# The 5x5 value convolution of an attention phase: twenty taps on TensorE in four column groups, five on VectorE

## The chip, the cores and the metric

The kernel runs on one core of a Trainium2 chip. The metric is the device time of one execution in microseconds, the median of a few runs; lower is better.

## The reference, cut to what matters

Four layers follow one another. Only the first is touched by the change; it works on 16 images of 128 channels and 56 x 56 pixels, in windows of 8 x 8 pixels (7 x 7 windows):

```python
x = x + dwconv3x3(x)                        # position
y = layernorm(x); q, k, v = y @ qkv_w + qkv_b
idx = top_k(mean_q @ mean_k.T, 4)           # for each window, 4 windows to attend to
o = softmax(q_window @ k[idx].T * SCALE) @ v[idx]      # 4 heads of 32 channels
o = (o + dwconv5x5(v) + lepe_b) @ wo_w + wo_b          # dwconv5x5: the value convolution
x = x + o
x = x + gelu(layernorm(x) @ mlp_w1 + b1) @ mlp_w2 + b2
```

`dwconv5x5` is depthwise: each channel has its own 25 taps and is not mixed with others.

## The kernel before

`attention_phase` keeps channels on the 128 partitions and works on one image at a time; the 56 rows of an image are seven chunks (`CPX` = 8 x 56 = 448 pixels), one for each row of windows. Everything is float32. Each engine has a program written out by hand, and counting semaphores (`S[...]`) tie them together; an engine takes its instructions strictly in the written order.

**Windows.** For each image `windows(b)` goes through 7 rows r of 7 windows v, written out as `row(...)`, with a loop over rows 1 to 4 (two passes of two rows). For window n TensorE does, in this order: `scores(n)`, which must wait for the exponentials of n-1 (`exp`) and for the keys that GpSimd gathered (`sel`); `weigh_values(n-2)`; `turn_values(n)`; `turn_probs(n-1)`; then fillers, which belong to no window: taps of the value convolution for chunk r+1 (`lepe`, v = 1 to 6), two to three taps of the position convolution of the next image (`conv`, v = 0 and 1), and the two means of its layernorm (`mean` at v = 3, `var` at v = 6). VectorE takes the maxima (`score_max`), adds finished outputs (`outputs`), does its own taps (`tap`), the reciprocal (`invert`), and pieces of the next image (`position`, `residual`, `norm`, `deviation`, `window_sums`). ScalarE does `copy_probs(n-1)`, `exponent(n)`, `turned_values(n)`, `normalise(n)`, and for the next image `log_var` and `deviate` at v = 1, `affine` at v = 4, `square` at v = 5. GpSimd copies the four chosen windows of keys and values for each window (`kvsel`, L957).

**The value convolution.** The values lie with a border of two in `vpad` (60 x 60). For each chunk nine taps are matmuls of 448 columns with a diagonal 128 x 128 matrix (`diag5`), and 16 are VectorE instructions (`DVE_TAPS`), each a whole chunk. In the last row VectorE does 10, TensorE six more (`lepe_last`) for VectorE to add (`rest_of_taps`).

**Tail.** After the windows of image b come out-projection, second layernorm and MLP (`tail`), mixed with the projections of image b+1. Between the last two `mlp_out` TensorE does the nine taps of chunk 0 of the next image (`first_lepe`). The last step on VectorE is `finish`. `x1` holds the image after the position convolution, `x2` the image after attention, and `std2` is laid over `x1`. At the end of its pass GpSimd copies the next image from `x1n` to `x1` chunk by chunk (`moved`, L968), as `z` of that chunk is done, and goes on to the next image's windows.

SyncE issues the loads and stores of whole images (`serve`).

Of the kernel before, what the change touches and what calls it, by code (L numbers as in the profile page):

```python
# [799 lines left out]
DVE_TAPS = 16  # L800
LAST_TAPS = 10
# [6 lines left out]
def attention_phase(nc, B, x_d, w, out_img):  # L808
    with ExitStack() as ctx:
# [3 lines left out]
        sem = lambda name: ctx.enter_context(cleared_semaphore(nc, "at_" + name))  # L813

# [6 lines left out]
        diag5 = sb("diag5", [C, 25, C])  # L821
# [9 lines left out]
        x2 = sb("x2", [C, HW])  # L831
# [32 lines left out]
                 "top topidx issue sel issue_pe q qc qrow s vt vtc nb exp rec pn pt ptc pv oc lepe lepe2 qb wo x2 mean2 dev2 sq2 var2 std2 rn2 z "  # L864
# [21 lines left out]
        def std2(c):  # L886
            return x1[:, ck(c)]
# [4 lines left out]
        def ck(c):  # L892
            return slice(c * CPX, (c + 1) * CPX)
# [3 lines left out]
        @block.sync  # L897
        def _(sp):
            for dst, src in ((ident, w["ident"]), (mean_of, w["mean_of"]), (vec, w["vec0"]), (taps3, w["taps3"]), (taps5, w["taps5"]),
                             (wqkv, w["wqkv"]), (wo, w["wo"]), (w1, w["w1"]), (w2, w["w2"])):  # L900
                sp.dma_start(dst[:], src).then_inc(S["const"], 16)
            def load(b):
                sp.dma_start(padded[:].rearrange("c h w -> c (h w)"), x_d[bass.ds(b, 1)].rearrange("o c n -> (o c) n")).then_inc(S["load"], 16)

            def choice(b):
                sp.wait_ge(S["topidx"], at(b + 1))
                sp.wait_ge(S["sel"], at(NW * b))
                sp.dma_start(chosen[:].rearrange("o (w k) -> o w k", k=TOPK), top_at[:, 0:TOPK]).then_inc(S["chosen"], 16)

            def store(b):  # L910
                sp.wait_ge(S["fin"], at(NCK * (b + 1)))
                sp.dma_start(out_img[bass.ds(b, 1)].rearrange("o c n -> (o c) n"), z[:]).then_inc(S["stored"], 16)

            def serve(b, more):
                if more:
                    sp.wait_ge(S["x1"], at(NCK * (b + 2)))
                    load(b + 2)
# [6 lines left out]
            choice(0)  # L924
            if B > 2:
                with sp.Fori(0, B - 2) as b:
                    serve(b, True)
            serve(B - 2, False)
            store(B - 1)
            sp.wait_ge(S["stored"], 16 * B + START)  # L930

        @block.gpsimd
        def _(pool):
# [38 lines left out]
        def _(pe):  # L972
            for n in ("conv mean var kv qkm logit q s vt pt pv lepe lepe2 wo mean2 var2 m1 m2".split()):
                pe.sem_inc(S[n], START)
            pe.wait_ge(S["diag"], 34)
            pe.wait_ge(S["const"], 144)
# [91 lines left out]
            def lepe(b, r, taps, first=False):  # L1068

                for k in taps:  # L1070
                    if k == DVE_TAPS and not first:

                        pe.wait_ge(S["tapped"], at(DVE_TAPS * (NCK * b + r - 1) + 1))
                    mm = pe.matmul(bank[7][:, 0:CPX], diag5[:, k, :], vpad[:, bass.ds(r * WIN + k // 5, WIN), k % 5:k % 5 + W],  # L1074
                                   start=(k == DVE_TAPS), stop=(k == 24))
                    if k == 24:
                        mm.then_inc(S["lepe"], 1)

            def lepe_last(b, taps):

                for k in taps:
                    if k == LAST_TAPS:

                        pe.wait_ge(S["tapped"], at(DVE_TAPS * (NCK * (b + 1) - 1) + 1))
                    mm = pe.matmul(bank[7][:, 0:CPX], diag5[:, k, :], vpad[:, (NCK - 1) * WIN + k // 5:NCK * WIN + k // 5, k % 5:k % 5 + W],
                                   start=(k == LAST_TAPS), stop=(k == DVE_TAPS - 1))
                    if k == DVE_TAPS - 1:
                        mm.then_inc(S["lepe2"], 1)
# [8 lines left out]
            def mean2(b, c):  # L1097
                pe.wait_ge(S["x2"], at(NCK * b + c + 1))
                if c >= 1:
                    pe.wait_ge(S["dev2"], at(NCK * b + c))  # L1100
                pe.matmul(bank[2][:, 0:CPX], mean_of[:], x2[:, ck(c)], start=True, stop=True).then_inc(S["mean2"], 1)
# [34 lines left out]
            def first_lepe(b):  # L1136
                pe.wait_ge(S["vpad"], at(NCK * (b + 1)))
                pe.wait_ge(S["topidx"], at(b + 1))
                pe.sem_inc(S["issue_pe"], 1)
                lepe(b, 0, range(DVE_TAPS, 25), first=True)  # L1140

            def windows(b, more):
                def row(r, odd, first, last):
                    for v in range(NWIN):
# [9 lines left out]
                        if last and 1 <= v < NWIN - 1:  # L1154
                            taps = DVE_TAPS - LAST_TAPS
                            lepe_last(b, range(LAST_TAPS + taps * (v - 1) // (NWIN - 2), LAST_TAPS + taps * v // (NWIN - 2)))
                        if not last and v >= 1:
                            taps = 25 - DVE_TAPS
                            lepe(b, r + 1, range(DVE_TAPS + taps * (v - 1) // (NWIN - 1), DVE_TAPS + taps * v // (NWIN - 1)))
# [55 lines left out]
        def _(dve):  # L1215
            for n in ("posed tapped x1 dev rn vpad ysum qkmc lcopy top topidx nb rec oc x2 dev2 rn2 z fin".split()):
                dve.sem_inc(S[n], START)
            dve.wait_ge(S["const"], 144)
            for k in range(9):
                dve.tensor_scalar(diag3[:, k, :], ident[:], taps3[:, k:k + 1], None, ALU.mult).then_inc(S["diag"], 1)  # L1220
            for k in range(25):
                dve.tensor_scalar(diag5[:, k, :], ident[:], taps5[:, k:k + 1], None, ALU.mult).then_inc(S["diag"], 1)  # L1222
# [87 lines left out]
            def tap(b, r, k, v):  # L1310

                if k == 0:
                    dve.wait_ge(S["lepe"], at(NCK * b + r + 1))
                else:
                    dve.wait_ge(S["tapped"], at(DVE_TAPS * (NCK * b + r) + k))
                    if v >= 2:
                        dve.wait_ge(S["oc"], at(NW * b + NWIN * r + v - 1))
                start = bank[7][:, 0:CPX].rearrange("c (r w) -> c r w", w=W) if k == 0 else sums(r)
                dve.scalar_tensor_tensor(out=sums(r), in0=vpad[:, bass.ds(r * WIN + k // 5, WIN), k % 5:k % 5 + W],  # L1319
                                         scalar=taps5[:, k:k + 1], in1=start, op0=ALU.mult, op1=ALU.add).then_inc(S["tapped"], 1)  # L1320

            def rest_of_taps(b, r):

                dve.wait_ge(S["lepe2"], at(b + 1))
                dve.wait_ge(S["tapped"], at(DVE_TAPS * (NCK * b + r) + LAST_TAPS))
                dve.wait_ge(S["oc"], at(NW * b + NWIN * r + NWIN - 2))
                dve.tensor_tensor(sums(r), sums(r), bank[7][:, 0:CPX].rearrange("c (r w) -> c r w", w=W), ALU.add)\
                   .then_inc(S["tapped"], DVE_TAPS - LAST_TAPS)

            def residual2(b, c):  # L1330
                dve.wait_ge(S["wo"], at(NCK * b + c + 1))
                dve.wait_ge(S["moved"], at(NCK * b + c + 1))
                dve.sem_inc(S["issue"], 1)
                dve.scalar_tensor_tensor(out=x2[:, ck(c)], in0=bank[c % 2][:, 0:CPX], scalar=V["wo_b"], in1=x1[:, ck(c)],
                                         op0=ALU.add, op1=ALU.add).then_inc(S["x2"], 1)

            def deviation2(b, c):
                dve.wait_ge(S["mean2"], at(NCK * b + c + 1))
                dve.sem_inc(S["issue"], 1)
                dve.tensor_tensor(z[:, ck(c)], x2[:, ck(c)], bank[2][:, 0:CPX], ALU.subtract).then_inc(S["dev2"], 1)  # L1340
# [8 lines left out]
            def finish(b, c):  # L1349
                dve.wait_ge(S["m2"], at(NCK * b + c + 1))  # L1350
                dve.scalar_tensor_tensor(out=z[:, ck(c)], in0=bank[2 + c % 2][:, 0:CPX], scalar=V["mlp_b2"], in1=x2[:, ck(c)],  # L1351
                                         op0=ALU.add, op1=ALU.add).then_inc(S["fin"], 1)

            def windows(b, more):
                def row(r, odd, first, last):
                    for v in range(NWIN):
                        n = b * NW + r * NWIN + v
                        score_max(n, buf(odd, v))
                        taps = LAST_TAPS if last else DVE_TAPS
                        done, end = share(taps, v), share(taps, v + 1)  # L1360
# [23 lines left out]
                    if last:  # L1384
                        rest_of_taps(b, r)
# [45 lines left out]
        def _(act):  # L1431
# [4 lines left out]
            act.wait_ge(S["const"], 144)  # L1436
# [583 lines left out]

def lay_out(i):
# [11 lines left out]
    def block_diagonal(a):  # L2033
# [14 lines left out]
        "taps5": L0["lepe_w"].reshape(C, 25),  # L2048
        "wqkv": L0["qkv_w"], "wo": L0["wo_w"], "w1": L0["mlp_w1"],
# [29 lines left out]
```

## Time and profile before

| | |
|---|---|
| median of 3 runs | 10367.54 us (10364.58 to 10372.51) |
| the profiled execution | 10362.51 us |
| its span, first to last instruction | 10360.9 us |
| attention phase within the span | 0 to about 4660 us |
| one image in it | about 283 us, of them 195 us windows, 88 us tail |
| busy share of the span | TensorE 78%, VectorE 67%, ScalarE 47%, GpSimd 46% |

The remainder of the span is the other three layers, which the change leaves as they are. A busy share is an average over stages with different limits; starts and gaps within one window say more. The end of a matmul is modelled in the profile, so the distance between starts is the better measure.

### The profile page before, as it was taken

What the parts mean: (1) busy time and instruction counts of PE and PEld (TensorE: products, weight loads), DVE (VectorE), ACT (ScalarE), POOL (GpSimd) and SP (SyncE); (2) the same over time, 40 slices, a digit from 0 to 9 for tenths busy, and PEclk for the clock granted to TensorE, in tenths of its full rate; (3) what the DMA queues carried; (4) which work ended last, traced back from release to release, by engine and by line L of the source; (5) the groups of instructions that cost most, each with busy time, mean ns of one, the idle gap of its engine ahead of it and who ended that gap; (6) DMA issues with size and microseconds to landing.
All of it is one profiled execution on the core that took longest, in us unless ns stands there. A gap on an engine that the chain in (4) does not pass through costs nothing. (4 is left out here: it accounts for less than half of the span.)

```text
span 10360.9 us, 196491 instructions
## 1 busy us (share of the span) xinstructions
PE 8035.1 (78%) x50752; PEld 4914.9 (47%) x50752; DVE 6953.0 (67%) x15735; ACT 4840.9 (47%) x11167; POOL 4806.1 (46%) x6816
## 2 busy tenths in 40 slices
PE   6888889898888988875666777777677777766783
PEld 3444444444444444433455555555555555554331
DVE  4666666666666666654677777777777777774664
ACT  4666676666666666662223233322333233322445
POOL 1222222222222222224777777777777777772000
PEclk8999999999999999996788888888888888877886
DMA  0000000000000000005777777777777777773105
GB/s 17 14 15 15 8 15 15 15 15 8 15 15 15 15 15 15 2 17 177 235 240 242 240 240 245 241 234 242 242 240 239 240 238 243 238 217 111 68 0 198
DMA packets 373935, 1256.89 MB, mean 121 GB/s; under 512 B 69400, under 2 KB 70936, under 8 KB 358424
## 3 DMA queue, kind: packets, MB, share of 16 engines
q0 software_dynamic: 284672, 950.76, 31.4%
q1 hardware_dynamic: 85640, 267.50, 6.8%
q10 hardware_dynamic: 2448, 25.69, 0.7%
q8 instruction: 404, 6.62, 0.3%
q14 instruction: 771, 6.32, 0.2%
HBM read 1057.55 MB, written 186.12 MB: 120 GB/s over the span
## 5 line engine op out<-in xcount | busy, mean ns | idle before, releaser
L286 POOL DMA_INDIRECT sa_got<-scratch_table,sa_idx x3456 | 3481.2, 1007 | 1158.5 <-issue 978.1
L957 POOL COPY at_kvsel<-at_kv 128x128 f32 x3136 | 1159.7, 370 | 2430.7 <-PE at_bank L1043 1245.1
L361 DVE SCALAR_TENSOR_TENSOR sa_got<-sa_got,sa_frac 128x256 f32<-128x256 f32 x3456 | 1468.5, 479 | 881.4 <-DMA sa_got<-scratch_table,sa_idx 807.9
L533 PE MATMUL sa_p_turn<-sa_ident,sa_smp 128*128 128x128 f32 x3536 | 724.7, 323 | 1068.3 <-DVE sa_smp L367 1021.2
L689 ACT ACTIVATE sa_samp<-sa_p_turn 128x384 f32<-128x384 f32 (+1 forms) x1200 | 578.6, 486 | 2004.7 <-PE sa_p_turn L533 2003.0
L1319 DVE SCALAR_TENSOR_TENSOR at_oimg<-at_vpad,at_taps,at_oimg (+1 forms) x1584 | 1107.6, 699 | 156.6 <-DVE at_oimg L1307 67.6
L533 PEld LDWEIGHTS sa_p_turn<-sa_ident,sa_smp 128*128 128x128 f32 x3536 | 478.9, 165 | 1288.9 <-issue 1270.1
L367 DVE SCALAR_TENSOR_TENSOR sa_smp<-sa_got,sa_frac 128x128 f32<-128x128 f32 x3456 | 1012.4, 348 | 40.9
L541 PE MATMUL sa_p_conv<-sa_samp,sa_wdcn 128*128 128x256 f32 x3744 | 971.3, 411 | 9.5 <-ACT sa_img L697 9.5
L1074 PE MATMUL at_bank<-at_vpad,at_diag 128*128 (+1 forms) x2016 | 876.1, 549 | 2.3 <-DVE at_vpad L1267 2.3
L1487 ACT ACTIVATE at_prob<-at_scores,at_nmax 128x256 f32<-128x256 f32 x1568 | 725.5, 470 | 269.6 <-DVE at_nmax L1291 268.3
L541 PEld LDWEIGHTS sa_p_conv<-sa_samp,sa_wdcn 128*128 128x128 f32 x3744 | 755.0, 217 | 119.2 <-ACT sa_img L697 13.8
L1036 PE MATMUL at_scores<-at_kvsel,at_qrow 32*64 32x256 f32 x6272 | 522.5, 397 | 300.6 <-issue 261.6
L1495 ACT ACTIVATE at_prob<-at_prob,at_inv 128x256 f32<-128x256 f32 x1568 | 712.2, 501 | 45.1 <-issue 10.2
L1506 ACT ACTIVATE at_probT<-at_bank 128x512 f32<-128x512 f32 x784 | 467.1, 596 | 502.1 <-PE at_bank L1052 491.0
L1291 DVE TENSOR_REDUCE at_nmax<-at_scores 128x2 f32<-128x512 f32 x784 | 534.8, 682 | 96.1 <-issue 71.0
L1036 PEld LDWEIGHTS at_scores<-at_kvsel,at_qrow 32*64 32x64 f32 x6272 | 179.4, 130 | 836.0 <-issue 835.8
L1052 PE MATMUL at_bank<-at_ident,at_prob 128*128 128x128 f32 x3136 | 479.8, 276 | 26.0 <-ACT at_prob L1495 25.0
L985 PE MATMUL at_bank<-at_padded,at_diag 128*128 (+1 forms) x1120 | 472.1, 553 | 15.1 <-DVE at_diag L1222 15.1
L1798 PE MATMUL qu_bank<-qu_padded,qu_diag_w 128*128 128x448 bf16 x2016 | 400.5, 359 | 73.6 <-DVE qu_padded L1855 43.5
L1351 DVE SCALAR_TENSOR_TENSOR at_z<-at_bank,at_vec,at_x 128x448 f32<-128x448 f32 x112 | 76.6, 684 | 552.0 <-PE at_bank L1133 552.0
L968 POOL COPY at_x<-at_x1n 128x448 f32<-128x448 f32 x105 | 61.1, 582 | 826.0 <-DVE at_z L1347 826.0
(228 smaller groups left out, 14477.2 us busy)
## 6 DMA issues: line engine op xcount, KB each, us to landing
scratch_table<-sa_trow SPq DMA_DIRECT2D x416, 256.0 KB, 5.0
sa_got<-scratch_table,sa_idx POOLq DMA_INDIRECT x3456
at_padded<-in_x_pad SPq DMA_DIRECT2D x16, 1682.0 KB, 7.1
scratch_after<-at_z SPq DMA_DIRECT2D x16, 1568.0 KB, 5.6
sa_shared<-scratch_after SPq DMA_DIRECT2D x16, 1568.0 KB, 10.0
sa_xin<-scratch_after SPq DMA_DIRECT2D x64, 392.0 KB, 6.0
scratch_after<-sa_img ACTq DMA_DIRECT2D x16, 1568.0 KB, 7.8
qu_xin<-scratch_after SPq DMA_DIRECT2D x16, 1568.0 KB, 6.5
```

The lines of the kernel that those rows point to most:

```text
L286: pool.indirect_dma_start(out=got[rows, slot, k, :], out_offset=None, in_=tables[j][:, :], in_offset=bass.IndirectOffsetOnAxis(ap=cells[ro ...
L361: last = dve.scalar_tensor_tensor(out=got[rows, slot, k, 0:2 * C], in0=got[rows, slot, k, 2 * C:4 * C], scalar=parts(tap)[:, 0:1], in1=got ...
L367: last = dve.scalar_tensor_tensor(out=smp[rows, g, k, :], in0=got[rows, slot, k, C:2 * C], scalar=parts(tap)[:, 1:2], in1=got[rows, slot, ...
L533: last = pe.transpose(p_turn[(j + t + g) % 2][:, k * TP:k * TP + m], smp[0:m, g, k, :], ident[0:m, 0:m])
L541: last = pe.matmul(p_conv[:, 0:width], wdcn[:, k, :], samp[:, (j + c) % 2, k, 0:width], start=(k == 0), stop=(k == 8))
L689: act.activation(to, src, ACT.Copy).then_inc(S["copied"], 1)
L957: copy = pool.tensor_copy(kvsel[:, buf(odd, v), :, k, :], kv[:, bass.ds(src, 1), :, :].rearrange("c o t p -> c (o t) p"))
L1036: last = pe.matmul(p_scores[h % 2 * WPX:(h % 2 + 1) * WPX, h // 2, 0:TOPK * WPX], qrow[p, odd, v, :], kvsel[p, i, 0, :, :].rearrange("c k ...
L1074: mm = pe.matmul(bank[7][:, 0:CPX], diag5[:, k, :], vpad[:, bass.ds(r * WIN + k // 5, WIN), k % 5:k % 5 + W], start=(k == DVE_TAPS), stop= ...
L1319: dve.scalar_tensor_tensor(out=sums(r), in0=vpad[:, bass.ds(r * WIN + k // 5, WIN), k % 5:k % 5 + W], scalar=taps5[:, k:k + 1], in1=start, ...
L1487: last = act.activation(prob[:, i, g, :], p_scores[:, g, 0:TOPK * WPX], ACT.Exp, bias=nmax[:, i, g:g + 1], accum_out=tot[:, i, g:g + 1])
L1495: last = act.activation(prob[:, i, g, :], prob[:, i, g, :], ACT.Copy, scale=inv[:, i, g:g + 1])
```

## The change

- `diag5` and its 25 set-up instructions are gone. `packed` (128 x 4 x 5 x 32, loaded from the host) holds, for each group g of 32 channels and each tap row k, a 128 x 32 matrix: its 128 rows are four shifts (tap columns 0 to 3) of the 32 channels, its 32 columns the channels.
- `v4` holds for a chunk, twice over, the same layout of the data: partition block s of 32 has the values of the 32 channels of group g, shifted by s pixels. It is filled by DMA: `store_values` writes `vpad` to DRAM (`v_img`) once an image, and `load_values` reads it back in four DMAs for each chunk.
- `lepe` does five rounds for a chunk, k = 0 to 4. A round is four matmuls of 448 columns, 128 x 32 each, one for each group, into the four 32-partition blocks of the same bank. Rounds stand at v = 2 to 6, one each. They wait for `v4` and, at k = 0, for `tapped`.
- VectorE does five taps for every chunk (tap column 4), at most one in a window, all ahead of `invert`. `lepe_last` and `rest_of_taps` are gone.
- `x2` is gone: `residual2` adds into `x1`, and `std2` is laid over `oimg`. So GpSimd's `moved` copies wait for `fin` in place of `z`.
- Marker increments (`issue`) stand behind more waits.

```diff
-DVE_TAPS = 16
-LAST_TAPS = 10
+SHIFTS = 4
+DVE_TAPS = 5
...
         def std2(c):
-            return x1[:, ck(c)]
+            return oimg[:, ck(c)]
...
+            def store_values(b, first=False):
+                sp.wait_ge(S["vpad"], at(NCK * (b + 1)))
...
+                sp.dma_start(v_img[:], vpad[:].rearrange("c h w -> c (h w)")).then_inc(S["vstored"], 16)
+            def load_values(b, r, first=False):
+                if r == 0:
+                    sp.wait_ge(S["vstored"], 16 * b + 16)
...
+                sp.wait_ge(S["lepe"], at(NCK * b + max(0, r - 1)))
...
+                for k in range(SHIFTS):
+                    sp.dma_start(v4[32 * k:32 * k + 32, r % 2, :, 0:V4_USED],
+                                 v_img.rearrange("(g c) n -> c g n", g=SHIFTS)[:, :, r * WIN * WP + k:r * WIN * WP + k + V4_USED]).then_inc(S["v4"], 16)
             def serve(b, more):
+                for r in range(1, NWIN):
+                    load_values(b, r)
                 if more:
                     sp.wait_ge(S["x1"], at(NCK * (b + 2)))
                     load(b + 2)
                 choice(b + 1)
+                store_values(b + 1)
+                load_values(b + 1, 0)
                 store(b)
...
                 for c in range(NCK):
-                    pool.wait_ge(S["z"], at(NCK * b + c + 1))
+                    pool.wait_ge(S["fin"], at(NCK * b + c + 1))
                     pool.wait_ge(S["x1"], at(NCK * (b + 1) + c + 1))
...
+            def lepe(b, r, odd, rounds):
+                for k in rounds:
+                    if k == 0:
+                        pe.wait_ge(S["v4"], 64 * (NCK * b + r) + 64)
+                        pe.wait_ge(S["tapped"], at(DVE_TAPS * (NCK * b + r - 1) + 1))
...
+                    for g in range(SHIFTS):
+                        last = pe.matmul(bank[7][32 * g:32 * g + 32, 0:CPX], packed[:, g, k, :],
+                                         v4[:, odd, g, :].rearrange("c (h w) -> c h w", w=WP)[:, k:k + WIN, 0:W], start=(k == 0), stop=(k == 4))
...
-                lepe(b, 0, range(DVE_TAPS, 25), first=True)
+                lepe(b, 0, 0, range(5))
...
-                        if last and 1 <= v < NWIN - 1:
-                            taps = DVE_TAPS - LAST_TAPS
-                            lepe_last(b, ...)
-                        if not last and v >= 1:
-                            taps = 25 - DVE_TAPS
-                            lepe(b, r + 1, ...)
+                        if not last and v >= 2:
+                            lepe(b, r + 1, 1 - odd, [v - 2])
...
-                        tap(b, r, done, v)
+                        for k in range(done, end):
+                            tap(b, r, k, v)
                         invert(n, buf(odd, v))
-                        for k in range(done + 1, end):
-                            tap(b, r, k, v)
```

## Rows read from the trace of the kernel before

**Rows 1.** The page, costliest groups: busy us, mean ns, idle before.

```profile
L1319 DVE SCALAR_TENSOR_TENSOR at_oimg<-at_vpad,at_taps,at_oimg (+1 forms) x1584 | 1107.6, 699 | 156.6 <-DVE at_oimg L1307 67.6
```

**Rows 2.** Busy us (instructions) of PE, PEld, DVE, ACT, POOL in windows, tail; clock; DMA.

```profile
1010.40:1205.50 195.10, 174.53 (x1689) 93.33 (x1688) 153.85 (x308) 150.32 (x424) 70.77 (x188) 0.99 0.05 19
1205.50:1293.60 88.10, 77.55 (x193) 37.13 (x192) 27.06 (x50) 39.09 (x68) 6.42 (x15) 0.94 0.01 1
```

**Rows 3.** Timeline of TensorE, one window of the last image: start us, us.

```profile
4501.69 0.66 PE L1036 MATMUL at_scores<-at_kvsel,at_qrow 32*64 32x256 f32 x8 [0.20 <-issue]
4502.28 0.45 PE L1064 MATMUL at_bank<-at_probT,at_vT 128*32 128x64 f32 x16
...
4502.93 0.60 PE L1052 MATMUL at_bank<-at_ident,at_prob 128*128 128x128 f32 x4
4503.37 0.93 PE L1074 MATMUL at_bank<-at_vpad,at_diag 128*128 x2
4505.18 0.66 PE L1036 MATMUL at_scores<-at_kvsel,at_qrow 32*64 32x256 f32 x8 [0.88 <-issue]
```

**Rows 4.** Timeline of ScalarE in the same window.

```profile
4503.57 0.60 ACT L1506 ACTIVATE at_probT<-at_bank 128x512 f32<-128x512 f32 x1 [0.76 <-PE at_bank L1052]
```

**Rows 5.** Timeline of TensorE, window v = 0 of row 4 of one image.

```profile
1123.03 0.66 PE L1036 MATMUL at_scores<-at_kvsel,at_qrow 32*64 32x256 f32 x8
...
1124.72 2.42 PE L985 MATMUL at_bank<-at_padded,at_diag 128*128 x6
1127.07 0.66 PE L1036 MATMUL at_scores<-at_kvsel,at_qrow 32*64 32x256 f32 x8
```

**Rows 6.** Timeline of ScalarE in row 3 of the same image.

```profile
1104.80 0.61 ACT L1448 ACTIVATE at_std<-at_bank,at_eps 128x448 f32<-128x448 f32 x1
...
1114.38 0.47 ACT L1487 ACTIVATE at_prob<-at_scores,at_nmax 128x256 f32<-128x256 f32 x1 [0.50 <-DVE at_nmax L1291]
```

**Rows 7.** Timeline of TensorE: first scores of rows 1, 2, 3, 5, 6.

```profile
1039.31 0.45 PE L1036 MATMUL at_scores<-at_kvsel,at_qrow 32*64 32x256 f32 x4
...
1066.31 0.45 PE L1036 MATMUL at_scores<-at_kvsel,at_qrow 32*64 32x256 f32 x4
...
1094.18 0.66 PE L1036 MATMUL at_scores<-at_kvsel,at_qrow 32*64 32x256 f32 x8 [0.69 <-POOL at_kvsel L957]
...
1150.15 0.66 PE L1036 MATMUL at_scores<-at_kvsel,at_qrow 32*64 32x256 f32 x8
...
1176.64 0.45 PE L1036 MATMUL at_scores<-at_kvsel,at_qrow 32*64 32x256 f32 x4
```

**Rows 8.** Timeline of VectorE, its first maximum of row 3.

```profile
1097.70 0.69 DVE L1291 TENSOR_REDUCE at_nmax<-at_scores 128x2 f32<-128x512 f32 x1 [2.56 <-issue]
```

**Rows 9.** Timeline of TensorE from `first_lepe` into the next image's windows.

```profile
1284.45 6.99 PE L1074 MATMUL at_bank<-at_vpad,at_diag 128*128 128x448 f32 x18
...
1293.62 0.66 PE L1036 MATMUL at_scores<-at_kvsel,at_qrow 32*64 32x256 f32 x8
...
1298.81 0.99 PE L1036 MATMUL at_scores<-at_kvsel,at_qrow 32*64 32x256 f32 x8 [1.76 <-issue]
...
1304.48 0.66 PE L1036 MATMUL at_scores<-at_kvsel,at_qrow 32*64 32x256 f32 x8
```

**Rows 10.** Timeline of VectorE there: last `finish`, first maximum.

```profile
1293.73 0.68 DVE L1351 SCALAR_TENSOR_TENSOR at_z<-at_bank,at_vec,at_x 128x448 f32<-128x448 f32 x1 [8.40 <-PE at_bank L1133]
1296.89 0.69 DVE L1291 TENSOR_REDUCE at_nmax<-at_scores 128x2 f32<-128x512 f32 x1 [2.48 <-issue]
```

**Rows 11.** Timeline of GpSimd: last `moved` copy, fourth copy of window 0.

```profile
1254.90 0.56 POOL L968 COPY at_x<-at_x1n 128x448 f32<-128x448 f32 x1 [0.49 <-DVE at_z L1347]
...
1260.64 0.29 POOL L957 COPY at_kvsel<-at_kv 128x128 f32 x1 [0.37 <-issue]
```

**Rows 12.** Timeline of TensorE at the start of the tail, first projections.

```profile
1209.71 4.81 PE L1014 MATMUL at_bank<-at_y,at_wqkv 128*128 128x448 f32 x6
```

**Rows 13.** The page, DMA issues: KB each, median us to landing.

```profile
at_padded<-in_x_pad SPq DMA_DIRECT2D x16, 1682.0 KB, 7.1
```

More of the change, by code:

```diff
@@ L799 @@
 LOG_AND_EXP = "natural_log_exp_and_others"
-DVE_TAPS = 16
-LAST_TAPS = 10
+SHIFTS = 4
+DVE_TAPS = 5
+WP = W + 4
+V4 = 12 * WP
+V4_USED = 11 * WP + W
 DVE_TAPS3 = 4
@@ L820, in attention_phase @@
         diag3 = sb("diag3", [C, 9, C])
-        diag5 = sb("diag5", [C, 25, C])
+        packed = sb("packed", [C, SHIFTS, 5, 32])
+        v4 = sb("v4", [C, 2, SHIFTS, V4])
         wqkv = sb("wqkv", [C, 3 * C])
@@ L899, in _ @@
             for dst, src in ((ident, w["ident"]), (mean_of, w["mean_of"]), (vec, w["vec0"]), (taps3, w["taps3"]), (taps5, w["taps5"]),
+                             (packed, w["taps5_packed"]),
                              (wqkv, w["wqkv"]), (wo, w["wo"]), (w1, w["w1"]), (w2, w["w2"])):
@@ L906, in choice @@
                 sp.wait_ge(S["topidx"], at(b + 1))
+                sp.sem_inc(S["issue"], 1)
                 sp.wait_ge(S["sel"], at(NW * b))
+                sp.sem_inc(S["issue"], 1)
                 sp.dma_start(chosen[:].rearrange("o (w k) -> o w k", k=TOPK), top_at[:, 0:TOPK]).then_inc(S["chosen"], 16)
@@ L924, in _ @@
             choice(0)
+            store_values(0, first=True)
+            load_values(0, 0, first=True)
             if B > 2:
@@ L928, in _ @@
             serve(B - 2, False)
+            for r in range(1, NWIN):
+                load_values(B - 1, r)
             store(B - 1)
@@ L972, in _ @@
         def _(pe):
-            for n in ("conv mean var kv qkm logit q s vt pt pv lepe lepe2 wo mean2 var2 m1 m2".split()):
+            for n in ("conv mean var kv qkm logit q s vt pt pv lepe wo mean2 var2 m1 m2".split()):
                 pe.sem_inc(S[n], START)
-            pe.wait_ge(S["diag"], 34)
-            pe.wait_ge(S["const"], 144)
+            pe.wait_ge(S["diag"], 9)
+            pe.wait_ge(S["const"], 160)
             def conv(b, c, taps):
@@ L1066, in weigh_values @@
                 last.then_inc(S["pv"], 1)
-            def lepe(b, r, taps, first=False):
-                for k in taps:
-                    if k == DVE_TAPS and not first:
+            def lepe(b, r, odd, rounds):
+                for k in rounds:
+                    if k == 0:
+                        pe.wait_ge(S["v4"], 64 * (NCK * b + r) + 64)
                         pe.wait_ge(S["tapped"], at(DVE_TAPS * (NCK * b + r - 1) + 1))
[L1074 to L1088, printed above, removed]
+                        pe.sem_inc(S["issue_pe"], 1)
+                    for g in range(SHIFTS):
+                        last = pe.matmul(bank[7][32 * g:32 * g + 32, 0:CPX], packed[:, g, k, :],
+                                         v4[:, odd, g, :].rearrange("c (h w) -> c h w", w=WP)[:, k:k + WIN, 0:W], start=(k == 0), stop=(k == 4))
+                    if k == 4:
+                        last.then_inc(S["lepe"], 1)
             def out_proj(b, c):
@@ L1100, in mean2 @@
                     pe.wait_ge(S["dev2"], at(NCK * b + c))
-                pe.matmul(bank[2][:, 0:CPX], mean_of[:], x2[:, ck(c)], start=True, stop=True).then_inc(S["mean2"], 1)
+                pe.matmul(bank[2][:, 0:CPX], mean_of[:], x1[:, ck(c)], start=True, stop=True).then_inc(S["mean2"], 1)
             def var2(b, c):
@@ L1315, in tap @@
                     dve.wait_ge(S["tapped"], at(DVE_TAPS * (NCK * b + r) + k))
-                    if v >= 2:
-                        dve.wait_ge(S["oc"], at(NW * b + NWIN * r + v - 1))
+                    dve.wait_ge(S["oc"], at(NW * b + NWIN * r + v - 1))
+                dve.sem_inc(S["issue"], 1)
                 start = bank[7][:, 0:CPX].rearrange("c (r w) -> c r w", w=W) if k == 0 else sums(r)
[L1319 to L1328, printed above, removed]
+                dve.scalar_tensor_tensor(out=sums(r), in0=vpad[:, bass.ds(r * WIN + k, WIN), 4:4 + W],
+                                         scalar=taps5[:, 5 * k + 4:5 * k + 5], in1=start, op0=ALU.mult, op1=ALU.add).then_inc(S["tapped"], 1)
             def residual2(b, c):
@@ L1333, in residual2 @@
                 dve.sem_inc(S["issue"], 1)
-                dve.scalar_tensor_tensor(out=x2[:, ck(c)], in0=bank[c % 2][:, 0:CPX], scalar=V["wo_b"], in1=x1[:, ck(c)],
+                dve.scalar_tensor_tensor(out=x1[:, ck(c)], in0=bank[c % 2][:, 0:CPX], scalar=V["wo_b"], in1=x1[:, ck(c)],
                                          op0=ALU.add, op1=ALU.add).then_inc(S["x2"], 1)
@@ L1358, in row @@
                         score_max(n, buf(odd, v))
-                        taps = LAST_TAPS if last else DVE_TAPS
-                        done, end = share(taps, v), share(taps, v + 1)
+                        done, end = share(DVE_TAPS, v), share(DVE_TAPS, v + 1)
                         if v >= 2:
@@ L2018, in program, with packed_taps @@
     quantised_phase(nc, B, after2, peak, d, out)
+def packed_taps(taps):
+    import numpy as np
+    whole = np.zeros((SHIFTS, 32, SHIFTS, 5, 32), np.float32)
+    n = np.arange(32)
+    for k in range(SHIFTS):
+        for g in range(SHIFTS):
+            whole[k, n, g, :, n] = taps[32 * g:32 * g + 32, 0, :, k]
+    return whole.reshape(C, SHIFTS, 5, 32)
 def lay_out(i):
```

30 lines of the change are left out of this document (18 added, 12 removed).

## The prediction

> **What bounds the kernel now.** I read the page first, for size: the 16 taps of VectorE are its largest group, 1107.6 us at 0.70 us each [rows 1]. That looks like the prize, but busy time is a price only on an engine that sets the pace. So next the busy time by stretch of one image: in the 195 us of windows TensorE is busy 175 us, VectorE 154, ScalarE 150; in the 88 us of the tail TensorE 78, VectorE 27 [rows 2]. No engine is full in the windows, so what counts is the order within a window, which the timelines show.
>
> In the last image, which carries no work for a next one, scores start at 4501.69 and again at 4505.18: 3.49 us, though TensorE idles 0.88 us [rows 3]. The loop that closes there: the transposes of the probabilities end 1.84 us after the scores started (4502.93 + 0.60), ScalarE, which had waited 0.76 us for them, copies them and then does the exponentials, and the next scores wait for these [rows 3, 4]. VectorE has no part in that loop as long as its maximum is early. This 3.49 us is the floor of a window, and the change moves nothing in it.
>
> Fillers of TensorE have room from 1.68 us (4503.37) to 3.49 us, so 1.8 us are free. A tap costs 0.75 us: six instructions, three taps, go from 1124.72 to the next scores at 1127.07. Three do not fit: that window takes 4.04 us [rows 5]. Before, three taps' worth of filler stands at v = 0, 1 and 6. Elsewhere VectorE stretches a window: ScalarE's exponential waits 0.50 us for a maximum that stood behind taps [rows 6]. Rows of windows thus take 27.0, 27.9, 28.9, 27.1 and 26.5 us (rows 1 to 5; 1039.31, 1066.31, 1094.18, 1123.03, 1150.15, 1176.64) [rows 5, 7], against 7 x 3.49 = 24.4.
>
> **A round of the new convolution.** The trace has no 128 x 32 matmul of 448 columns, but it has both neighbours. `weigh_values` uses the same tile form, 128 x 32 in four column groups, each with its own moving data: 16 instructions in 0.45 us, where two instructions of one 448-column tap take 0.75 us, so 64 columns cost 0.053 us each and 16 in a row would be 0.86 us before the last drains. `scores` issues four tiles once each, as a round does: 8 instructions of 256 columns take 0.59 us to the next start, where eight in a row would be 1.7 us [rows 3, 5]. So the tiles overlap nearly fully. Bounds: full overlap 0.75 us a round, none 3.0 us. I take 0.75 plus 0.1 on each side for the switch of form (the 0.59 less 2 x 0.213 is 0.16), by the nearer row.
> The Trainium skill, TensorE: Matmul & The Clock Gate, Part 3, gives 3.07 times for four tiles of 512 columns packed by rows; by it a round would be an estimated 0.97 us, and the total some 16 us more. Its page TensorEngine Tiling (Array Packing), Key Properties, says that a change of tiling mode drains TensorE, which speaks against ten more switches a row; the trace's gaps agree at about 0.1 us each.
>
> **Windows.** By window: v = 0 keeps three `conv` taps, 4.04. v = 1 has two, 1.5 us, and fits: 3.49, was 4.04. v = 2, 4, 5 have one round, 3.49. v = 3 and 6 have a round and a mean, 0.95 + 0.75 = 1.7 against 1.8 of room: 3.5 to 3.6. VectorE loses 11 of 16 taps and drops out. But ScalarE has `log_var` and `deviate` at v = 1, two instructions of about 0.6 us [rows 6], against 0.76 us of slack [rows 4], so v = 2 gets 3.9. A row: 4.04 + 3.49 + 3.9 + 3.55 + 3.49 + 3.49 + 3.55 = 25.5 us. Rows 1, 4, 5 gain 1.5, 1.6, 1.0. Row 2 gains 0.5 only: its end waits for GpSimd's gather behind the jump of the loop [rows 7], which nothing here shortens. Row 3 gains 2.9: its first maximum came 2.56 us after VectorE's previous instruction, at the jump [rows 8], and VectorE now reaches that jump some 1.4 us sooner, two taps having gone from between; v = 0 falls from 5.4 to about 4.04, the remainder as in row 4. Row 0 gains 0.5 (v = 6), row 6 0.4, which had fewer taps. Sum 8.4 us an image; bounds 6 (v = 3 and 6 miss their room) and 11 (each window at the floor but v = 0). The last image is at its floor: nothing.
>
> **Tail.** `first_lepe` takes 6.8 us of TensorE on the way to the last `finish` [rows 9]; five rounds take 3.75 + 0.2. Gain 2.9. The new store (1.84 MB) and load (1.47 MB) start when `vpad` is full, some 36 us ahead; at 7.1 us for 1682 KB [rows 13] they take 8 + 7 us with issue: hidden by over 15 us. TensorE waits there if this cover goes.
>
> **The moved copies: the price.** This is the edit that looks like bookkeeping. GpSimd's seven `moved` copies stand ahead of its gather for the next image, and now wait for `fin`. Call F the start of the last `finish`, 1293.73 before [rows 10]. From the last `moved` copy to the end of the fourth gather copy it is 6.0 us (1254.90 to 1260.93), loop jump included [rows 11]. Before, that lay some 33 us ahead of the scores that need it. After: 0.68 + 0.25 + 6.0, scores(0) at F + 7.0, before at F - 0.1 [rows 9, 10]. Part of it was lost anyway: VectorE's first maximum comes at F + 3.2, behind its own jump [rows 10]. TensorE stands idle from F to F + 7 and then is slow: after 1.76 us of idle the scores already took 0.99 us for 0.66 [rows 9], and six 448-column instructions at the low level of 1.2 GHz take 4.8 us [rows 12] for 2.4. So scores(1) comes at F + 7.0 + 0.9 + 0.4 plus 2.9 to 4.8 of `conv`: F + 11.2 to 13.1, and scores(2) 3.5 to 5 us later, F + 14.8 to F + 18; before it was F + 10.75. I take F + 16: loss 5.2, bounds 4.1 and 7.5.
>
> **Once.** In image 0 nothing covers the first store and load: 15 us of transfers and 5 of rounds at the low clock level, in place of nine taps at some 8 to 9: +11 us, and the 25 diagonals of the set-up, which are off, give a little back: +9.
>
> **Queues.** SyncE issues the loads of chunk 1 only after `store(b)`: store and four loads, 3 MB, land by about F + 12 to F + 14 (13 us by rows 13's rate). TensorE wants them in v = 2, about F + 18. Hidden, with 4 us to spare. Later chunks are asked for a row ahead (25 us against 8).
>
> **Sum.** Per image -8.4 - 2.9 + 5.2 = -6.1 us; 15 such images -92; once +9: -83. The profiled execution of 10362.5 would become 10280; the median stands 5 us above it, so 10285 us. Most of VectorE's 11 taps a chunk (about 790 us busy) buys nothing.
>
> **Rivals.**
> - *The start costs little.* Windows at the floor, clock back at once: -11 - 3 + 4.1 = -9.9 an image, 10224 us. For it: all bounds can fall together. Against: ScalarE's slack. 0.15.
> - *Column groups overlap in pairs only* (the other side). For it: 448 columns keep four streams running seven times longer than 64 do. A round is 1.5 us. v = 3 and 6 go to 4.15, windows gain 3.6, `first_lepe` loses 0.8, the start 5.2: +2.4 an image, +45 in all, 10412 us. It decides from a round of about 1.2 us. 0.09. With no overlap at all (3.0 us) a row takes 33 us and the kernel over 11000: 0.02.
> - *Chunk 1's load is late.* If the 2.9 KB pieces move at half the rate, TensorE waits 4 to 5 us in v = 2 of row 0: +70, 10355 us. 0.08.
> - *The clock falls within windows,* TensorE having less to do. Against it: one-tap windows with 0.88 us idle ran at full level [rows 3]. One fall a row costs some 0.7 us (twice the 0.33 that the slow scores lost [rows 9]; an estimate): +74, 10359 us. 0.09.
> - *My sum,* 10240 to 10325. 0.57.
>
> **Numbers.** A measurement here can tell about 0.2%, 21 us. Faster: my sum, the cheap start and part of the late cases, 0.78; same 0.10; slower 0.12. Range 10210 to 10365: it takes in the cheap start and the two late cases, and leaves out the pairs and the tail of the first.
>
> **What would show it.** Window starts at 3.49 us for v = 1, 4, 5 and 3.9 at v = 2; starts of four packed instructions a few ns apart, 0.75 us a round; scores(0) about 7 us behind the last `finish`, and GpSimd's gather named as what released it; no wait of TensorE on `v4` but in image 0. I am wrong if a round takes over 1 us, if rows stay at 27 us (something other than fillers and VectorE stretches them), or if scores(2) comes later than F + 18.

## The result, and the profile after

The changed kernel takes 10333.9 us (median of 8 runs, 10327.52 to 10345.23), the kernel before beside it 10363.33 us (8 runs). The ratio is 0.9976, interval 0.9968 to 0.9985: 0.24% faster. The forecast was 82 us less; about 27 us came (27.7 by the spans of the two profiled executions). The direction held and the time lies in the range, but the size is a third of what the sum said.

First, as answers to [rows 1], VectorE's large group in the attention phase (busy us, mean ns, idle before):

```profile
L1343 DVE SCALAR_TENSOR_TENSOR at_oimg<-at_vpad,at_taps,at_oimg (+1 forms) x448 | 307.1, 685 | 93.7 <-DVE at_oimg L1331 33.8 <-issue 33.1
```

and TensorE's new group on the page of the changed kernel:

```profile
L1115 PE MATMUL at_bank<-at_v,at_packed 128*32 128x448 f32 x4480 | 527.6, 553 | 17.2 <-DMA at_v<-scratch_values 17.2
```

VectorE's large group has shrunk from 1584 to 448 instructions, 800 us of busy time for 27 us of time. TensorE waited for `v4` 17.2 us in the whole phase, all of it in image 0.

The same two stretches of an image as in [rows 2], here of image 7 (windows, then tail; columns as there).

```profile
2132.90:2319.00 186.10, 159.41 (x1808) 78.72 (x1808) 108.33 (x236) 148.65 (x425) 64.81 (x192) 0.98 0.25 55
2319.00:2413.10 94.10, 75.03 (x214) 34.89 (x215) 27.39 (x51) 39.11 (x68) 5.12 (x11) 0.91 0.20 60
```

The windows are 9 us shorter; the stretch from there to the next image's first scores is 6 us longer with less work in it, and its granted clock fell from 0.94 to 0.91. That is most of the result in two lines: much of what the windows won is given back at the seam, the stretch between the last `finish` of one image and the windows of the next.

TensorE's timeline, v = 3 of row 3, beside [rows 3, 5]: a round is eight instructions, and 2225.58 to 2226.47 is the round with its switch of form.

```profile
2223.81 0.66 PE L1075 MATMUL at_scores<-at_kvsel,at_qrow 32*64 32x256 f32 x8 [1.10 <-issue]
...
2225.58 0.96 PE L1115 MATMUL at_bank<-at_v,at_packed 128*32 128x448 f32 x8
2226.47 1.02 PE L1033 MATMUL at_bank<-at_x1n,at_mean_of 128*128 x2
2227.42 0.66 PE L1075 MATMUL at_scores<-at_kvsel,at_qrow 32*64 32x256 f32 x8
```

A round costs 0.89 us with the switch, and v = 3 takes 3.61. The first scores of rows 1 to 4, beside [rows 7]:

```profile
2159.16 0.66 PE L1075 MATMUL at_scores<-at_kvsel,at_qrow 32*64 32x256 f32 x8
...
2184.75 0.66 PE L1075 MATMUL at_scores<-at_kvsel,at_qrow 32*64 32x256 f32 x8
...
2212.24 0.86 PE L1075 MATMUL at_scores<-at_kvsel,at_qrow 32*64 32x256 f32 x8 [1.67 <-POOL at_kvsel L996]
...
2238.02 0.66 PE L1075 MATMUL at_scores<-at_kvsel,at_qrow 32*64 32x256 f32 x8
```

Rows 1, 2, 3 take 25.6, 27.5 and 25.8 us, forecast 25.5, 27.4 and 26. Now the seam, beside [rows 9 to 11]: TensorE, VectorE's last `finish`, GpSimd's last `moved` copy and first gather copy (the matmuls in the first line are the five rounds of `first_lepe`, 3.97 us for the 6.99 us that its nine taps took).

```profile
2397.74 3.97 PE L1115 MATMUL at_bank<-at_v,at_packed 128*32 128x448 f32 x40
...
2413.11 1.13 PE L1075 MATMUL at_scores<-at_kvsel,at_qrow 32*64 32x256 f32 x8 [8.96 <-POOL at_kvsel L996]
...
2418.03 0.66 PE L1075 MATMUL at_scores<-at_kvsel,at_qrow 32*64 32x256 f32 x8
...
2421.14 0.66 PE L1075 MATMUL at_scores<-at_kvsel,at_qrow 32*64 32x256 f32 x8
```

```profile
2404.20 0.69 DVE L1367 SCALAR_TENSOR_TENSOR at_z<-at_bank,at_vec,at_x 128x448 f32<-128x448 f32 x1 [5.66 <-PE at_bank L1163]
```

```profile
2405.12 0.56 POOL L1007 COPY at_x<-at_x1n 128x448 f32<-128x448 f32 x1 [5.79 <-DVE at_z L1367]
2410.56 0.30 POOL L996 COPY at_kvsel<-at_kv 128x128 f32 x1 [4.87 <-issue]
```

With F at 2404.20, scores(0) stands at F + 8.9, named as released by GpSimd's gather, and scores(2) at F + 16.9. From GpSimd's last `moved` copy to its first gather copy, a stretch with the jump of its loop in it, it is 5.4 us. In the kernel before it was 3.7, from the `moved` copy at 1254.90 in [rows 11] to this one:

```profile
1258.63 0.29 POOL L957 COPY at_kvsel<-at_kv 128x128 f32 x1 [3.16 <-issue]
```

Over 14 images the stretch takes 3.7 to 4.0 us before (3.8 on average) and 4.7 to 5.6 after (5.2).

Two losses that the sum did not have. In row 6, which has no rounds, TensorE's scores at v = 3 run slow and the window takes 4.8 us in this image (so in 6 of 14 images; 3.76 in the others):

```profile
2300.56 1.09 PE L1075 MATMUL at_scores<-at_kvsel,at_qrow 32*64 32x256 f32 x8 [1.99 <-issue]
...
2305.38 0.66 PE L1075 MATMUL at_scores<-at_kvsel,at_qrow 32*64 32x256 f32 x8 [0.66 <-issue]
```

And the last image, 170.0 us from first to last scores before, takes 176.6. Its windows in the kernel before and in the changed one (the clock is the third figure from the end):

```profile
4409.00:4580.00 171.00, 137.62 (x1531) 74.39 (x1530) 117.80 (x247) 130.64 (x387) 68.82 (x188) 0.98 0.03 11
```

```profile
4370.00:4547.00 177.00, 125.90 (x1648) 64.03 (x1649) 73.61 (x176) 130.51 (x387) 59.63 (x193) 0.91 0.24 51
```

Means over 14 images (13 seams), worked out from the starts of scores and `finish` (us). "Windows" is scores(2) to the last scores, "tail" from there to F, "seam" from F to scores(2). Each ratio is to the kernel before as it ran beside that run.

| kernel | windows | tail | seam | row 6, v = 3 | last image | median | ratio to before |
|---|---|---|---|---|---|---|---|
| before | 177.5 | 95.0 | 10.8 | 3.76 | 170.0 | 10363.3 | 1 |
| changed | 171.1 | 91.9 | 17.0 | 4.23 | 176.6 | 10333.9 | 0.9976 (0.9968 to 0.9985) |
| before_fin | 177.5 | 95.3 | 17.4 | 3.76 | 171.7 | 10464.5 | 1.0104 (1.0089 to 1.0120) |
| before_five | 172.1 | 92.9 | 10.0 | 3.76 | 169.4 | 10252.9 | 0.9902 (0.9887 to 0.9917) |
| after_sixteen | 176.2 | 92.7 | 16.9 | 3.83 | 179.8 | 10428.2 | 1.0052 (1.0037 to 1.0068) |
| small_loads | 171.0 | 91.9 | 16.5 | 4.40 | 182.2 | 10315.0 | 0.9957 (0.9942 to 0.9972) |
| early_only | 171.0 | 91.9 | 17.0 | 4.71 | 176.4 | 10338.8 | 0.9973 (0.9962 to 0.9983) |
| gather_first | 173.7 | 91.8 | 10.6 | 4.46 | 181.4 | 10288.6 | 0.9930 (0.9917 to 0.9944) |
| gather_small | 171.0 | 92.1 | 10.2 | 4.44 | 181.5 | 10220.2 | 0.9862 (0.9847 to 0.9877) |
| gather_early | 170.8 | 92.2 | 10.2 | 4.53 | 173.9 | 10235.3 | 0.9873 (0.9858 to 0.9888) |
| filler | 170.5 | 91.9 | 16.9 | 3.76 | 169.6 | 10321.1 | 0.9955 (0.9942 to 0.9969) |
| gather_early_filler | 170.4 | 90.2 | 9.5 | 3.76 | 170.5 | 10187.2 | 0.9827 (0.9813 to 0.9840) |
| jump_first | 169.3 | 90.2 | 10.2 | 3.79 | 168.6 | 10180.7 | 0.9815 (0.9801 to 0.9828) |

From the last image's last scores to the end of the program it is 5774 to 5796 us in all of these: the tail of that image and the other three layers. That scatter is part of every single profiled span.

### The profile page after: what moved, and what is told of

Same layout as the page of the kernel before. It is cut to its first block and busy times, and to the rows that moved or that the text cites. A ratio compares the mean times of both kernels' runs of the same rounds, so it can differ in the third digit from the quotient of the medians.

```text
span 10333.2 us, 197974 instructions
## 1 busy us (share of the span) xinstructions
PE 7735.3 (75%) x53024; PEld 4636.1 (45%) x53024; DVE 6222.1 (60%) x14558; ACT 4817.1 (47%) x11167; POOL 4694.5 (45%) x6816
## 5 line engine op out<-in xcount | busy, mean ns | idle before, releaser
L996 POOL COPY at_kvsel<-at_kv 128x128 f32 x3136 | 1042.5, 333 | 1966.1 <-issue 1362.7
L1507 ACT ACTIVATE at_prob<-at_prob,at_inv 128x256 f32<-128x256 f32 x1568 | 712.8, 502 | 44.4 <-issue 10.2
L1321 DVE RECIPROCAL at_inv<-at_tot 128x2 f32<-128x2 f32 x784 | 130.2, 166 | 818.6 <-ACT at_prob L1499 817.6
L1115 PE MATMUL at_bank<-at_v,at_packed 128*32 128x448 f32 x4480 | 527.6, 553 | 17.2 <-DMA at_v<-scratch_values 17.2
L677 ACT ACTIVATE sa_trow<-sa_p_misc 128x512 f32<-128x512 f32 x416 | 248.9, 598 | 378.8 <-PE sa_p_misc L523 351.0
```

What stands on the lines that cost most here:

```text
L996: copy = pool.tensor_copy(kvsel[:, buf(odd, v), :, k, :], kv[:, bass.ds(src, 1), :, :].rearrange("c o t p -> c (o t) p"))
L1115: last = pe.matmul(bank[7][32 * g:32 * g + 32, 0:CPX], packed[:, g, k, :], v4[:, odd, g, :].rearrange("c (h w) -> c h w", w=WP)[:, k:k + W ...
L1507: last = act.activation(prob[:, i, g, :], prob[:, i, g, :], ACT.Copy, scale=inv[:, i, g:g + 1])
```

## The experiments

**gather_first.** The changed kernel, the gather of windows 0 and 1 ahead of the moved copies:

```diff
+            gather_two(0)
             with pool.Fori(0, B - 1) as b:
                 windows(b)                  # row 0 from v = 2 on
+                gather_two(b + 1)
                 for c in range(NCK):
                     pool.wait_ge(S["fin"], at(NCK * b + c + 1))
```

> The changed kernel, with GpSimd's gather for windows 0 and 1 of the next image ahead of its seven moved copies. Theory one (the late gather is the lost gain): from the last finish, F, to scores(0) the changed kernel takes 8.9 us where the kernel before took -0.1, and 2.6 us of it come back in v = 0 and 1; with the gather first, scores(0) stands at F again, scores(2) at about F + 10.5 instead of F + 17.1, so 6 to 6.6 us for each of 15 images: 90 to 100 us below the changed kernel, 10235 to 10245 us, ratio to before 0.988. Rival (the wait is TensorE's or VectorE's own restart behind the tail, and GpSimd only named last): scores(0) moves, but scores(2) stays near F + 15, and the gain is under 30 us.

Measured 0.9930, 47 us less than the changed kernel by the ratios, half of what was expected. The seam did what the theory said, 17.0 to 10.6 us; but 2.6 us come back in the windows, all in row 0 (v = 2 takes 5.90 us and v = 3 4.58 on average). TensorE's timeline shows what is late next:

```profile
2377.44 1.01 PE L1084 MATMUL at_scores<-at_kvsel,at_qrow 32*64 32x256 f32 x8 [2.87 <-issue]
...
2385.41 0.66 PE L1084 MATMUL at_scores<-at_kvsel,at_qrow 32*64 32x256 f32 x8
...
2390.05 0.96 PE L1124 MATMUL at_bank<-at_v,at_packed 128*32 128x448 f32 x8 [2.80 <-DMA at_v<-scratch_values]
```

It is the load of chunk 1 of `v4`, at F + 15.4 here (F is 2374.61), issued behind the store of the image. The forecast had it landed by F + 12 to F + 14 and hidden; in the changed kernel it is hidden only because the gather is later still. Scores(0) stands at F + 2.3, not at F: TensorE idles 2.87 us there for nothing that the profile shows. The rival's wait of TensorE's own is thus there, but small.

**before_fin.** The kernel before, `pool.wait_ge(S["z"], ...)` turned into `S["fin"]`, and nothing else.

> The kernel before with one edit of the change: the moved copies wait for fin in place of z. Theory one: scores(0) goes from F - 0.1 to F + 7 to F + 7.5 (no value loads stand beside the jump), v = 0 and 1 give 2 us back, so +5 us an image, +75 us, 10440 us, ratio 1.007. Rival (the copies' place is harmless, the loss lies in the new loads and waits): within 10 us of before.

Measured 1.0104, 107 us slower: the price of the bookkeeping edit alone, above what was expected. Its seam is 17.4 us against 10.8, so 6.6 us an image. GpSimd's stretch takes 4.4 us here (4.4 to 4.8 over 14 images, 4.6 on average), beside the image's store but without any load of `v4`:

```profile
2475.37 0.56 POOL L968 COPY at_x<-at_x1n 128x448 f32<-128x448 f32 x1 [8.52 <-DVE at_z L1351]
2479.81 0.29 POOL L957 COPY at_kvsel<-at_kv 128x128 f32 x1 [3.88 <-issue]
```

**before_five.** The kernel before with five taps on VectorE, TensorE's nine as they were (three in the last row; eleven taps, seven there, are left out of the sum). The cut shows the order of VectorE's instructions alone:

```diff
-                        tap(b, r, done, v)
+                        for k in range(done, end):      # 5 taps, at v = 0, 2, 4, 5, 6
+                            tap(b, r, k, v)
                         invert(n, buf(odd, v))
-                        for k in range(done + 1, end):
-                            tap(b, r, k, v)
```

> The kernel before with VectorE doing five taps for a chunk (three in the last row) in place of 16 and ten; TensorE keeps its nine, so 11 taps are left out of the sum. It tells VectorE's share of the gain in the windows from TensorE's. Theory one: VectorE's share is in v = 4 (4.10 to 3.49), part of v = 2, and v = 0 of row 3 (5.3 to 4.1), some 4 us an image; v = 1 and v = 6 stay at 4.04, as three fillers stand there: 60 us below before, 10305 us. Rival (VectorE's load was covered throughout): rows stay at 27.0 us and the time within 15 us of before.

Measured 0.9902, 102 us faster, where 60 was expected. TensorE's timeline of row 4, from window 2 to window 5:

```profile
2474.94 0.66 PE L1038 MATMUL at_scores<-at_kvsel,at_qrow 32*64 32x256 f32 x8
...
2485.41 0.66 PE L1038 MATMUL at_scores<-at_kvsel,at_qrow 32*64 32x256 f32 x8
```

The three windows take 10.47 us, each at the floor of 3.49, with TensorE's nine taps in place. A row takes 26.1 us here and 25.6 in the changed kernel: of the 6.5 us an image that the windows gained, 5.4 come from VectorE's taps. What the twenty taps on TensorE add is 0.5 us a row, as v = 1 and 6 leave 4.04, while v = 2 pays 0.35 back (3.84 for 3.49) and v = 3 0.12. The 0.35 is what the prediction put down to ScalarE's two instructions at v = 1; no run tests that. The tail is 2.1 us shorter too, though no instruction of it was changed: its granted clock is 0.96 on average, for 0.93 before. Why it is higher isn't shown, so that part isn't laid at one edit.

**after_sixteen.** The changed kernel with VectorE's load as before (cut to the added instruction):

```diff
+            def extra_tap(b, r, j):
+                dve.wait_ge(S["extra"], at(71 * b + 11 * r + j))
+                rows_of = vpad[:, bass.ds(r * WIN, WIN), 4:4 + W]
+                dve.scalar_tensor_tensor(out=more_taps[:]..., in0=rows_of, scalar=taps5[:, 4:5], in1=rows_of, ...)
```

> The changed kernel with VectorE's load as before: 11 further instructions of a tap's size in each row (5 in the last), at the places that the kernel before had them, writing a tile that nobody reads. What remains of the gain is TensorE's side. Theory one (in the windows most of the gain is VectorE's, as the kernel before with five taps gave 5.4 us an image of the 6.5 there): v = 2, 4 and row 3's v = 0 are stretched again, rows go back to 26.3 to 27 us, and the time is 60 to 90 us above the changed kernel, 10400 to 10425 us, slower than before. Rival (TensorE's fewer fillers carry the gain, and VectorE drops out of the sum either way): rows stay near 25.6 and the time within 20 us of the changed kernel.

Measured 1.0052, 79 us above the changed kernel by the ratios: theory one. TensorE's side alone would have made this change a loss. The windows go back to 176.2 us, of the 177.5 before. Rows 1, 4 and 5 take 26.1 to 26.4 us, rows 2 and 3 28.0 and 27.9. The extra taps wait for nothing on TensorE, so they are not the old load in every wait.

**small_loads.** The changed kernel with 8 pixels in place of 716 in each load of `v4`; the convolution reads zeros for the others.

> The changed kernel with its 448 row loads into v4 cut from 716 to 8 pixels a channel (the same number of transfers, waits and semaphores, 1.3 MB less in each; the value convolution reads zeros for the rest, so the output is not the reference's). Theory one (the transfers lengthen GpSimd's jump): GpSimd's way from its last moved copy to the first gather copy, 5.4 us after and 3.7 before, falls back to 3.7, and scores(0) comes 1.7 us sooner, 25 us in all. Rival (the jump is longer because of where the code now lies, or the store of the image alone does it): it stays near 5.4 us, and the time stays within 10 us of the changed kernel's. Windows v = 1 to 6 stay as they are under both.

Measured 0.9957, 20 us less than the changed kernel. GpSimd's stretch takes 4.4 to 4.9 us in place of 4.7 to 5.6: it does not fall to 3.7, so the theory holds for about 0.6 us of the 1.3. before_fin, which has the store beside the stretch and no load, has the same 4.6 us; that the store makes the other 0.7 isn't tested, as no run takes it away. Scores(0) comes 0.8 us sooner, the wait in image 0 is 11.5 us for 17.2, and v = 4 of row 0 falls from 3.91 to 3.49.

**early_only.** The changed kernel, chunk 1 loaded ahead of the store:

```diff
                 load_values(b + 1, 0)
+                load_values(b + 1, 1)
                 store(b)
```

> The changed kernel with the load of chunk 1 ahead of the image's store, GpSimd's order as it is. Theory: while the gather is late the load is covered, so this alone gives nothing but a slightly shorter jump: 0 to -10 us against the changed kernel, 10324 to 10334 us, where the same edit gave 45 us behind gather_first. Rival (the load was a wait of its own all along): -30 us or more.

Measured 0.9973 against 0.9976: nothing in time, as the theory has it. In the trace two small things cancel: v = 4 of row 0 falls from 3.91 to 3.49 us, so the load was not quite covered, and v = 3 of row 6 rises from 4.23 to 4.71.

**gather_small.** gather_first and small_loads together (zeros in the sum again).

> gather_first with the row loads cut to 8 pixels a channel (the convolution reads zeros for the rest). In gather_first the 6.4 us won up to scores(2) are half lost in v = 2 and 3 of row 0 (5.90 and 4.58 us), where TensorE waited 2.8 us for chunk 1 of v4. Theory (that load, issued behind the store of the image, took the place of the gather): v = 2 and 3 of row 0 fall to 3.8 and 3.6, scores(0) stands at F + 2 or less, 3 us an image, 45 us below gather_first, 10245 us. Rival (window 2's gather, behind GpSimd's jump, is the next wait): v = 2 falls by 1 us only, and the time by 15 us.

Measured 0.9862, 70 us less than gather_first; v = 2 and 3 of row 0 fall to 3.79 and 3.61.

**gather_early.** gather_first and early_only together; it computes the whole.

> gather_first with the load of chunk 1 issued by SyncE ahead of the image's store, in place of behind it. Theory: TensorE no longer waits on v4 in row 0, v = 2 is 3.8 to 4.5; 3 us an image, 45 us below gather_first: 10245 us, ratio to before 0.989. And the jumps of GpSimd and TensorE, which now stand beside the store alone, take 4.4 us (as without loads) in place of 5.2. Rival: window 2's gather then ends the wait, and only 15 us come.

Measured 0.9873, 59 us less than gather_first, where the same edit alone gave nothing. TensorE's round in v = 2 of row 0 no longer waits:

```profile
2367.08 0.66 PE L1086 MATMUL at_scores<-at_kvsel,at_qrow 32*64 32x256 f32 x8
...
2368.85 0.96 PE L1126 MATMUL at_bank<-at_v,at_packed 128*32 128x448 f32 x8
2370.86 0.66 PE L1086 MATMUL at_scores<-at_kvsel,at_qrow 32*64 32x256 f32 x8 [1.05 <-issue]
```

The second half of the expectation failed: GpSimd's stretch did not get shorter (4.1 to 5.7 us, 5.0 on average). Chunk 2 is then loaded right behind the store.

**filler.** The changed kernel with matmuls that nobody reads:

```diff
+                        if last and more and v in (2, 4, 5):
+                            filler(7)
...
+                        if not more and (last or v < 2):
+                            filler(2)
```

> The changed kernel plus matmuls whose result nobody reads, 384 columns each, in windows that have no filler: v = 2, 4, 5 of row 6, and v = 0, 1 and row 6 of the last image. Theory (TensorE's clock falls in windows without a filler): v = 3 of row 6 goes from 4.23 on average to 3.6 to 3.76, and the last image's windows from 176.6 to 171 us: -0.5 x 15 - 6 = -14 us, 10320 us. Rival (these windows are stretched by ScalarE or by transfers): no window gets shorter, and the time stays at 10334 us or grows.

Measured 0.9955, 22 us less than the changed kernel. The intervals of the two ratios touch, so the windows are the firmer evidence: row 6, v = 3 goes to 3.76 in every image, and the last image to 169.6 us, at a granted clock of 0.98 for the 0.91 above: more work, less time. With the gather and the load early too (gather_early_filler) that clock is full, where gather_early alone has 0.94. The last image's windows in `filler`, then in gather_early_filler:

```profile
4362.00:4532.00 170.00, 129.00 (x1684) 65.56 (x1688) 73.37 (x176) 130.57 (x387) 59.64 (x193) 0.98 0.25 53
4226.00:4397.00 171.00, 127.02 (x1689) 64.25 (x1688) 74.07 (x177) 130.68 (x388) 59.01 (x189) 1.00 0.24 54
```

**gather_early_filler.** The three edits together.

> gather_early and filler together. If both causes are what they seem, the gains add: 10245 - 14 = 10231 us, ratio to before 0.9875, and one image takes 273 us in place of 279.8. If the filler only helps where TensorE stood idle before the tail, it is 10245.

Measured 0.9827, more than the sum: 1.7% faster than before, seven times the gain of the change as it came. What it has beyond the sum is a tail of 90.2 us in place of 92.2, at a granted clock of 0.95 for 0.93, and a seam 0.7 us shorter. That row 6 hands the tail a faster TensorE does not explain it: in `filler` row 6 is as fast, and the tail stays at 91.9. This part stays open.

**jump_first.** GpSimd's loop turned, so that its jump lies ahead of the moved copies:

```diff
+            windows(0)
+            gather_two(1)
+            with pool.Fori(1, B - 1) as b:
+                move(b)
+                windows(b)
+                gather_two(b + 1)
```

> gather_early_filler with GpSimd's loop turned by one step, so that its jump lies ahead of the moved copies and not between the last of them and the gather of window 2. Theory (v = 2 of row 0, 4.29 us, is what that gather still costs): v = 2 falls to 3.8, row 2 is unchanged, 0.5 us an image, 8 us, 10179 us. Rival (v = 2 waits for chunk 1 or for the clock): no change.

Measured 0.9815 (0.9801 to 0.9828) against 0.9827: not told apart in time. In the trace v = 2 of row 0 falls from 4.29 to 3.87 us, but the seam ahead of it grows from 9.5 to 10.2, so scores(3) stands no sooner (F + 14.1 for F + 13.9) and the theory is not borne out. What fell is the end of row 2, which was to stay, from 4.94 to 4.17. And GpSimd's stretch is still there, though no jump lies in it now:

```profile
2333.12 0.56 POOL L1014 COPY at_x<-at_x1n 128x448 f32<-128x448 f32 x1 [5.78 <-DVE at_z L1394]
2338.15 0.30 POOL L991 COPY at_kvsel<-at_kv 128x128 f32 x1 [4.47 <-issue]
```

It takes 3.6 to 5.6 us, 4.5 on average, for 4.7 in gather_early_filler. The copy behind it is window 2's, which also waits for TensorE's transposes of window 0, so the two stretches are not quite alike; but no run shows that the jump is what fills the stretch at the seam.

## Why the prediction was wrong, step by step

- **A round**: 0.75 us and 0.14 for the switch, where 0.75 and 0.2 were forecast. Right; the column groups overlap fully at 448 columns too, and the pairs rival is out.
- **Windows**: forecast 8.4 us an image, measured 6.5. This step failed. Rows 1 to 5 were forecast at 7.5 and gave 7.2. The miss is in the two ends. Row 0 lost 0.4 in place of winning 0.5: the sum counted its v = 6 alone (4.04 to 3.61), but v = 2 and 3, at 3.49 before, pay 0.3 and 0.1 as in every row, and v = 4 takes 3.91, of which small_loads and early_only take 0.4 away: the loads behind the store. Row 6 lost 0.3 in place of winning 0.4: v = 1 wins 0.55, v = 2 pays 0.35, and v = 3 goes from 3.76 to 4.23. `filler` showed the last to be the clock: with TensorE kept at work the window goes back to 3.76.
- **Tail**: forecast 2.9, measured 3.1. Right: `first_lepe` takes 3.97 us for 6.99, and the granted clock of the tail is 0.93 in both kernels.
- **The moved copies**: named and placed rightly, sized too small. The step of 6.0 us, from the last `moved` copy to the end of the fourth gather copy, was read where the stretch stood beside almost no transfer; at the seam its first part takes 4.7 to 5.6 us for 3.7. Forecast 5.2 us, measured 6.2 of seam. It is the largest cost of the change: gather_first took 6.4 out of the seam, and before_fin priced it at 107 us. The prediction put the loop's jump into the stretch; jump_first leaves open how much of it the jump is.
- **The last image, "at its floor: nothing"**: this failed, +6.6 us. The rival of the clock was seen and given 0.09, against it the windows with 0.88 us idle. But these had a neighbour with two taps. Now v = 0 and 1 of a row have no filler there, and TensorE idles 1.7 us in both, one behind the other: the scores that follow took 1.13 us for 0.66. So that rival came about in part, where it had been priced for every row.
- **Once**: forecast +9, measured +8.8 in this trace, and +10.9 in the trace of `filler`, whose first image is the same; so the match is partly luck.
- **Queues, "hidden with 4 us to spare"**: nearly right in its outcome, but for 0.4 us in row 0, and with less to spare. The load landed at F + 15.4 in gather_first, later than F + 12 to F + 14.
- **"Most of VectorE's 11 taps buys nothing"**: 800 us busy bought some 100 us in before_five. The sentence holds by its number, but it led the eye to TensorE, whose side alone (after_sixteen) did not pay for the seam.

In all: 15 images x (-6.1) forecast, -48 us measured (-3.2 each), +6.6 for the last image, +8.8 once, and 5 us of scatter in the other layers give the 27.7 us by which the spans differ. The failed steps are the two end rows of the windows (1.6 us an image, 24 in all), the size of the seam (1.0 an image, 15 in all), and the last image (6.6). What stays open is the 2.9 us that TensorE idles ahead of scores(0) in gather_first, what fills GpSimd's stretch at the seam, and why TensorE's clock is higher in the tails of before_five and gather_early_filler, which are 2 us shorter.

## What to carry to other kernels

An edit that frees memory can move a wait onto another engine's queue; price it by everything that stands behind that wait, idle stretches included, and read these where the same transfers stand beside them. When a wait is hidden only because another one is longer, say so: taking the first away uncovers the second, and the two edits are worth more together (gather_early) than apart. And an engine relieved of work may lose its clock: where TensorE has idle windows in a row, look at its granted clock ahead of counting the gain.

## What the runs showed of the hardware

- Between the last `moved` copy and the first gather copy, with a jump of its loop in between, GpSimd took 3.7 to 4.0 us with almost no transfer under way, 4.4 to 4.8 beside a store of 1.6 MB (before_fin), and 4.7 to 5.6 with loads of 1.5 MB behind that store; with those loads cut to 8 pixels a channel it took 4.4 to 4.9 (small_loads).
- A jump by itself shows in the loop over rows. In the kernel before, GpSimd idles 4.3 us on average ahead of the first gather copy of row 3, which it reaches by a jump, and 1.2 us ahead of that of row 5, which it reaches without one.
- Four matmuls of 128 x 32 and 448 columns in four column groups, each with its own moving data, overlap fully: five rounds of them took 3.89 us from the first to the next matmul of another kind, 0.78 a round, where one 128 x 128 tap of 448 columns takes 0.75.
- Work without use made the kernel faster: some 384-column matmuls in idle windows raised the granted clock of the last image's windows from 0.91 to 0.98 (`filler`, 0.2% faster than the changed kernel) and from 0.94 to 1.00 (gather_early_filler against gather_early).
- Of the clock gate the Trainium skill, TensorE: Matmul & The Clock Gate, What's actually happening, says that a throttled clock is the default and that activity releases it; the trace agrees, as the scores after 1.99 us of idle took 1.09 us in place of 0.66.
